# Pairwise dot products of 27 features: a two-tile TensorE loop that reads a staged tile

## The diff under test

TensorE's loop body now holds two tiles instead of four: an outer loop over the four supers and an inner one that runs twice for each. Its transposes read one buffer, `stage`, instead of the slot of the tile. GpSimd copies each tile from 1 on into `stage`, in two halves (14 and 13 features); a half may be overwritten when TensorE has transposed the same half of the tile before. SyncE may load a new tile into a slot when GpSimd has staged the old one and its store has landed. Tile 0 is loaded in four pieces and tile 1 in two. The last super's pairs leave by GpSimd like the others, and the last tile's last product copies are shared between VectorE and ScalarE.

```diff
+        stage = sb("stage", [P, feats, dim])
...
-                    sp.wait_ge(tr_filled, filled(tr_fill(t, units - 1)))
+                    if t == 0:
+                        sp.wait_ge(tr_filled, filled(tr_fill(t, units - 1)))
+                    else:
+                        for h in range(2):
+                            sp.wait_ge(staged[h], t)
...
-            for u in (units - 2, units - 1):
-                wait_fill_copied(sp, turn_fill(supers - 1, u))
-            sp.dma_start(pairs_out(supers - 1), pairs[(supers - 1) % 2][:]).then_inc(last_pairs_stored, 16)
...
+            def stage_half(t, h):
+                wait_tile(pool, t, h)
+                if t >= 2:
+                    pool.wait_ge(tr_filled, filled(tr_fill(t - 1, per_half * (h + 1) - 1)))
+                f0, f1 = half_cut[h], half_cut[h + 1]
+                nc.gpsimd.tensor_copy(stage[:, f0:f1, :], tile_x[t % slots][:, f0:f1, :]).then_inc(staged[h], 1)
...
+            for t in range(1, tiles):
+                stage_half(t, 0)
+                s, at = divmod(t - 2, SUPER)
+                if s >= 1 and at == 0:
+                    store_super(s - 1)
+                stage_half(t, 1)
+            store_super(supers - 1)
...
-            with pe.Fori(0, rounds) as r:
-                with pe.Fori(0, 2) as p:
-                    i = r * 2 + p
-                    for m in range(SUPER):
+            with pe.Fori(0, supers) as i:
+                with pe.Fori(0, SUPER // 2) as h:
+                    for m in range(2):
                         for g in range(gram_units):
-                            with pe.If(p == 0):
-                                transpose_next(m + 1, m, g, r, i)
-                            with pe.Else():
-                                if m + 1 < SUPER:
-                                    transpose_next(SUPER + m + 1, m, g, r, i)
-                                else:
-                                    with pe.If(r == 0):
-                                        transpose_next(0, m, g, r, i)
+                            if m == 0:
+                                transpose_next(m, g, i, h)
+                            else:
+                                with pe.If(i * 2 + h != 2 * supers - 1):
+                                    transpose_next(m, g, i, h)
...
+            def copy_last_blocks(t, u):
+                t0 = (t % SUPER) * groups + u * gram_unit
+                if u == me:
+                    eng.wait_ge(gram_filled, gram_units * t + u + 1)
+                    copy(gram[0:used, t0:t0 + gram_unit, :],
+                         gram_ps[u][0:used, :, firsts:half_cols]).then_inc(block_copied[u], 1)
+                eng.wait_ge(block_copied[u], t + 1)
+                p0 = HALF_ROW * me
+                copy(gram[p0:p0 + firsts, t0:t0 + gram_unit, :],
+                     gram_ps[u][p0:p0 + firsts, :, 0:firsts]).then_inc(last_copied, 1)
```

More of the change, by code:

```diff
@@ L42, in build @@
     half_cut = [0, tr_cut[units // 2], feats]
+    per_half = units // 2
     turn_cut = [(firsts * u + units - 1) // units for u in range(units + 1)]
@@ L64, in build @@
         consts_ready = sem("consts_ready")
-        first_half = [sem(f"first_half{h}") for h in range(2)]
+        tile0_part = [sem(f"tile0_part{u}") for u in range(units)]
+        tile1_half = [sem(f"tile1_half{h}") for h in range(2)]
         x_loaded = [sem(f"x_loaded{s}") for s in range(slots)]
+        staged = [sem(f"staged{h}") for h in range(2)]
         x_stored = [sem(f"x_stored{s}") for s in range(slots)]
@@ L72, in build @@
         gram_copied = [sem(f"gram_copied{s}") for s in range(2)]
+        last_copied = sem("last_copied")
         block_copied = [sem(f"block_copied{n}") for n in range(2)]
@@ L76, in build @@
         steered = sem("steered")
-        last_pairs_stored = sem("last_pairs_stored")
         def pass_fill(m, u):
@@ L102, in rows, with wait_tile @@
             return ap[bass.ds(t * P, P)]
+        def wait_tile(eng, t, h):
+            if t == 0:
+                for u in range(per_half * h, per_half * (h + 1)):
+                    eng.wait_ge(tile0_part[u], 16)
+            elif t == 1:
+                eng.wait_ge(tile1_half[h], 16)
+            else:
+                eng.wait_ge(x_loaded[t % slots], 16 * (t // slots + (1 if t % slots > 1 else 0)))
         def pairs_out(s):
@@ L113, in load, with wait_loaded @@
                 sp.dma_start(tile_x[t % slots][:], rows(x, t)).then_inc(x_loaded[t % slots], 16)
+            def wait_loaded(t):
+                wait_tile(sp, t, 0)
+                if t < 2:
+                    wait_tile(sp, t, 1)
             def store(t):
-                if t == 0:
-                    for h in range(2):
-                        sp.wait_ge(first_half[h], 16)
-                else:
-                    sp.wait_ge(x_loaded[t % slots], 16 * (t // slots) + (0 if t % slots == 0 else 16))
+                wait_loaded(t)
                 dst = rows(out, t)[:, 0:flat].rearrange("p (f d) -> p f d", f=feats)
                 sp.dma_start(dst, tile_x[t % slots][:]).then_inc(x_stored[t % slots], 16)
+            for u in range(units):
+                f0, f1 = tr_cut[u], tr_cut[u + 1]
+                sp.dma_start(tile_x[0][:, f0:f1, :], x[0:P, f0:f1, :]).then_inc(tile0_part[u], 16)
             for h in range(2):
                 f0, f1 = half_cut[h], half_cut[h + 1]
-                sp.dma_start(tile_x[0][:, f0:f1, :], x[0:P, f0:f1, :]).then_inc(first_half[h], 16)
-            for t in range(1, slots):
+                sp.dma_start(tile_x[1][:, f0:f1, :], x[P:2 * P, f0:f1, :]).then_inc(tile1_half[h], 16)
+            for t in range(2, slots):
                 load(t)
@@ L137, in _ @@
                 store(t)
-            for u in (units - 2, units - 1):
-                wait_fill_copied(sp, turn_fill(supers - 1, u))
-            sp.dma_start(pairs_out(supers - 1), pairs[(supers - 1) % 2][:]).then_inc(last_pairs_stored, 16)
             for s in range(2):
-                sp.wait_ge(pairs_stored[s], 32 * (supers // 2 - s))
-            sp.wait_ge(steered, 16 * 2 * (supers - 1))
-            sp.wait_ge(last_pairs_stored, 16)
+                sp.wait_ge(pairs_stored[s], 32 * (supers // 2))
+            sp.wait_ge(steered, 16 * 2 * supers)
             for s in range(slots):
@@ L163, in _, with store_super @@
             most = P - P // 16
-            for s in range(supers - 1):
+            def stage_half(t, h):
[4 more added lines that the diff above has]
+                nc.gpsimd.tensor_copy(stage[:, f0:f1, :], tile_x[t % slots][:, f0:f1, :]).then_inc(staged[h], 1)
+            def store_super(s):
                 steer(2 * s, FIRST_ENGINE)
@@ L170, in _, with wait_slot_free, transpose_unit, transpose_next @@
                 store_pairs(s, most, P)
+            for t in range(1, tiles):
[5 more added lines that the diff above has]
+            store_super(supers - 1)
         @block.tensor
         def _(pe):
-            def wait_slot_free(fill, i=0):
-                pe.wait_ge(tr_copied[fill % 2], fills * i + 2 * (fill // 2))
-            def transpose_unit(slot, u, fill, i=0):
+            def wait_slot_free(fill, before=0):
+                pe.wait_ge(tr_copied[fill % 2], before + 2 * (fill // 2))
+            def transpose_unit(src, u, fill, before=0):
                 if fill >= 2:
-                    wait_slot_free(fill, i)
+                    wait_slot_free(fill, before)
                 for half, (f0, f1) in enumerate(halves(u)):
                     for f in range(f0, f1):
-                        last = nc.tensor.transpose(tr_ps[fill % 2][:, half, f - f0, :], tile_x[slot][:, f, :], ident[:])
+                        last = nc.tensor.transpose(tr_ps[fill % 2][:, half, f - f0, :], src[:, f, :], ident[:])
                 last.then_inc(tr_filled, 1)
-            def transpose_next(slot, m, g, r, i):
-                if g == 0:
-                    pe.wait_ge(x_loaded[slot], 16 if slot == 0 else 16 * r + 16)
+            def transpose_next(m, g, i, h):
+                pe.wait_ge(staged[g], SUPER * i + 2 * h + m + 1)
                 for u in (2 * g, 2 * g + 1):
-                    transpose_unit(slot, u, units + pass_fill(m, u), i)
-            def gram_products(m, g, i):
+                    later = 12 if m == 0 and g == 0 else 8
+                    transpose_unit(stage, u, units + pass_fill(m, u), fills * i + later * h)
+            def gram_products(m, g, i, h):
                 if g == 0:
@@ L198, in gram_products @@
                         fill = (units + pass_fill(m - 1, u)) if m > 0 else u
-                        pe.wait_ge(tr_copied[fill % 2], fills * i + 2 * (fill // 2 + 1))
-                pe.wait_ge(gram_copied[g], SUPER * i + m + 1)
+                        pe.wait_ge(tr_copied[fill % 2], fills * i + (8 if m > 0 else 12) * h + 2 * (fill // 2 + 1))
+                pe.wait_ge(gram_copied[g], SUPER * i + 2 * h + m + 1)
                 for q in range(gram_unit):
```

(63 more changed lines are left out.)

## The computation

```python
# r_embeddings: (2048, 27, 128) float32
interactions = jnp.einsum('bfd,bgd->bfg', embeddings, embeddings)
flat_interactions = interactions[:, _TRIU_I, _TRIU_J]      # triu_indices(27, k=1): 351 pairs
flat_embeddings = embeddings.reshape(B, -1)
y = jnp.concatenate([flat_embeddings, flat_interactions], axis=1)   # (2048, 3456 + 351)
```

## The kernel as it stood

| what | value |
|---|---|
| time, median of 3 runs (lowest, highest) | 152.22 us (151.26, 153.01) |
| profiled execution: its own time, its span | 152.66 us, 150.9 us |
| TensorE busy, matmuls | 126.4 us, 84% of the span |
| VectorE, ScalarE busy | 73.7 us, 70.3 us |
| GpSimd busy | 8.2 us |
| GpSimd, one DMA issue, mean | 703 ns (pairs), 647 ns (small transfers) |
| DMA moved | 59.63 MB, mean 395 GB/s |
| queue of SyncE, share of 16 engines | 91.4% |
| instruction queues, packets | 6 (0.10 MB) and 3 (0.02 MB) |
| chain that ended last | PE 76%, DMA 7%, issue 6%, ACT 4%, DVE 2% |

### One profiled run, no edit

The page is one execution under the profiler, slowest core; times in us unless marked ns, Lnnn a source line. Parts: engine busy times, 40 slices in busy tenths (PEclk is TensorE's granted clock), DMA queues, the critical chain, the costliest instruction groups (busy, mean ns, idle before and its releaser), DMA issues.

```text
span 150.9 us, 5821 instructions
## 1 busy us (share of the span) xinstructions
PE 126.4 (84%) x2584; PEld 116.5 (77%) x2584; DVE 73.7 (49%) x178; ACT 70.3 (47%) x153; POOL 8.2 (5%) x18
## 2 busy tenths in 40 slices
PE   0387875978499899999998999999998999999660
PEld 0376765867398789998997899999888999988550
DVE  4053716227027357466564663746646656374320
ACT  3064342453163824665657437366565264734510
POOL 3000000000000015000000060000000500000000
PEclk9999999999779999999999999999999999999867
DMA  5999999999999999999999999999999999999705
GB/s 150 422 436 425 426 433 419 430 429 320 425 422 418 422 429 415 422 428 426 429 422 422 418 429 410 439 427 429 422 429 422 422 412 393 416 409 425 319 32 191
DMA packets 6201, 59.63 MB, mean 395 GB/s; under 512 B 913, under 2 KB 1449, under 8 KB 2224
## 3 DMA queue, kind: packets, MB, share of 16 engines
q1 hardware_dynamic: 5280, 57.34, 91.4%
q0 software_dynamic: 912, 2.16, 3.8%
HBM read 28.31 MB, written 31.19 MB: 394 GB/s over the span
## 4 chain that ended last, share of the span: by engine, by line
PE 76%; DMA 7%; issue 6%; ACT 4%; DVE 2%; SPq 1%; DVEq 0%
PE gram_ps L205 37%; PE tr_ps L183 31%; PE tr_ps L218 8%; DMA tile_x<-in_x_dram 7%; DVE pairs L287 2%; ACT gram L270 2%; ACT gram L265 1%; ACT xT L256 1%; SPq L126 1%; DVEq L46 0%; DVEq L280 0%
## 5 line engine op out<-in xcount | busy, mean ns | idle before, releaser
L183 PE MATMUL tr_ps<-ident,tile_x 128*128 128x128 f32 x432 | 57.0, 285 | 10.6 <-DMA tile_x<-in_x_dram 7.4
L205 PE MATMUL gram_ps<-xT 128*53 128x52 f32 x2048 | 58.1, 215 | 5.8 <-issue 5.8
L205 PEld LDWEIGHTS gram_ps<-xT 128*53 128x53 f32 x2048 | 53.7, 129 | 11.2 <-issue 10.9
L183 PEld LDWEIGHTS tr_ps<-ident,tile_x 128*128 128x128 f32 x432 | 49.3, 146 | 13.1 <-issue 11.5
L256 ACT COPY xT<-tr_ps 128x512 f32<-128x512 f32 x64 | 39.5, 640 | 39.4 <-PE tr_ps L183 38.6
L256 DVE COPY xT<-tr_ps 128x384 f32<-128x384 f32 x64 | 34.5, 558 | 40.3 <-PE tr_ps L183 38.0
L265 DVE COPY gram<-gram_ps 117x416 f32<-117x416 f32 x16 | 9.5, 592 | 21.6 <-PE gram_ps L205 21.6
L265 ACT COPY gram<-gram_ps 117x416 f32<-117x416 f32 x16 | 8.1, 505 | 25.1 <-PE gram_ps L205 25.1
L270 DVE COPY gram<-gram_ps 26x416 f32<-26x416 f32 x32 | 18.7, 584 | 0.8
L218 PE MATMUL tr_ps<-ident,gram 117*128 117x117 f32 x104 | 15.1, 301 | 2.8 <-ACT gram L270 1.7
L218 PEld LDWEIGHTS tr_ps<-ident,gram 117*128 117x128 f32 x104 | 13.4, 209 | 4.4 <-issue 1.8
(11 more groups left out here) (2 smaller groups left out, 0.2 us busy)
## 6 DMA issues: line engine op xcount, KB each, us to landing
out_dram<-tile_x SPq DMA_DIRECT2D x16, 1728.0 KB, 34.9
tile_x<-in_x_dram SPq DMA_DIRECT2D x15, 1728.0 KB, 18.4
out_dram<-pairs POOLq DMA_DIRECT2D x3, 658.1 KB, 12.2
tile_x<-in_x_dram SPq DMA_DIRECT2D x1, 896.0 KB, 5.2
tile_x<-in_x_dram SPq DMA_DIRECT2D x1, 832.0 KB, 6.8
out_dram<-pairs SPq DMA_DIRECT2D x1, 702.0 KB, 4.1
out_dram<-pairs POOLq DMA_DIRECT2D x3, 43.9 KB, 13.4
steer_to<-in_x_dram POOLq DMA_DIRECT2D x3, 0.2 KB, 13.6
```

What stands on the lines that cost most here:

```text
L183: last = nc.tensor.transpose(tr_ps[fill % 2][:, half, f - f0, :], tile_x[slot][:, f, :], ident[:])
L205: last = nc.tensor.matmul(gram_ps[g][HALF_ROW * h:HALF_ROW * h + half_rows, q, 0:half_cols], two.rearrange("p b f -> p (b f)")[:, 1:HALF * ...
```

## Forecast, written ahead of the run

TensorE was taken to bound the kernel where the change acts, with DMA close behind. Terms -5.1 + 2.2 - 0.2 - 0.5 + 1.0 = -2.6 us, taken as -2.2, gave 150.0 us, range 147.0 to 153.2.

## Measured

New time over old: 1.0116, so slower.

The changed kernel takes 154.53 us (median of 6 runs, 153.03 to 155.16), the kernel before 152.68 us (6 runs, 151.26 to 153.50): ratio 1.0116, 95% interval 1.0066 to 1.0166, so it is slower by about 1.2%. The ratios and intervals in this document are estimates from the runs in the faster of two states, so they need not be the quotient of the two medians beside them, which are of all runs. The profiled execution took 154.61 us, with a span of 152.8 us; before, the span was 150.9 us.

A forecast was written before the change was run, and what follows sets the result against it.

The forecast's parts named there:

- the gain from the shorter loop: TensorE's first pass: halving the loop body drops the last two stops and the slow transposes, saving 5.1 us.
- four more jumps: TensorE's inner loop adds four jumps back to its head, 2.6 us at most, taken as 2.2 us lost.
- GpSimd's copies hide: Staging copies on GpSimd take 1.5 to 2.7 us a half tile, within the 3.3 us TensorE needs for it.
- The rival in which they take 4.0 us a half and pace every tile: GpSimd's copies and DMA issues pace every tile, kernel takes 155 us; slower by over 1% was given 0.18.
- tile 1 in halves: At the start, loading tile 1 in two halves gains about 0.2 us.
- the split of the last copies: In the tail, splitting the last copies saves 0.5 us.
- taken as -2.2 since DMA leaves little room: Whole kernel: summed change of -2.6 us cut to -2.2, as the DMA engines carry their own bytes until about 142 us.
- plus 1.0: In the tail, the last pairs need three GpSimd issues of 0.65 to 0.7 us, adding 1.0 us.

## Looking back

### Why the prediction was wrong

**The outcome in short.** Two things decided it. What the change gains on TensorE is worth next to nothing here, because the DMA engines set the end: with the last pairs put back on SyncE and all else changed, the kernel took 152.61 us against 152.28, ratio 1.0003 (interval 0.9949 to 1.0056); with a stretch in which TensorE waits for a load taken out as well, so that the last copies ended 9.4 us earlier than in the old kernel (136.7 against 146.1), the ratio was still 0.9980 (0.9950 to 1.0009). And sending the last pairs by GpSimd in two transfers costs what is left: with it the ratio is 1.0116, and put alone into the old kernel it made that slower by 1.7% (1.0168, interval 1.0092 to 1.0243).

**Right in direction, too small in size: the gain from the shorter loop.** The prediction read four stops in TensorE's first pass as instructions that arrive late, expected the first two to stay, and gave the shorter loop 5.1 us, less 2.2 us for four more jumps. The trace of the old kernel has an instruction packet of 16 KB in flight at 17.6, 24.1, 30.1 and 37.6 us, beside the stops at 18.4, 24.9, 31.5 and 37.0, which last 7.3 us together. Of six such packets three are left, and of the stops one of 0.46 us. This bears the reading out without proving it; why the first two stops went as well, though packets are in flight at 17.7 and 24.2 us in the changed kernel too, is not shown. The transposes of tile 5 begin at 41.57 us instead of 49.45, 7.9 us early. The four inner jumps cost 0.04 to 0.12 us each in the chain, 0.3 us together and not 2.2.

On jumps, the Trainium skill ("Runtime: NRT & Kernel Launch", section "Instruction fetch mechanics") says that a taken branch whose target lies outside a window of two pages forces a fetch before execution goes on. This trace does not agree: no 16 KB packet comes after 43.8 us, though the loop jumps back for five more passes of two tiles each. That the loop's code is longer than two such packets is a reading: three were fetched while its first three passes ran.

**Mostly right: GpSimd's copies hide.** They take 1.69 and 1.58 us a half against the forecast 1.5 to 2.7. The rival in which they take 4.0 us a half and pace every tile falls; that its 155 us lies near the measured 154.53 is chance. But the copy shows where a load comes just in time. TensorE's waits for GpSimd, 7.1 us in two places, are waits for tiles 1 and 12, and of each the last 1.8 to 1.9 us, 3.8 us together, passed after the load had landed, with the copy. The forecast put that at nothing. The two small terms came out: tile 1 in halves let its transposes begin 0.25 us earlier (0.2 forecast), though at the lower clock, 3.13 us for fourteen instead of 1.74; and the split of the last copies saved 0.4 us (0.5 forecast) between the last products and the last turn.

**Wrong: the step "taken as -2.2 since DMA leaves little room".** The prediction saw the DMA engines done at about 142 us, so that TensorE could gain a few microseconds before the two met. But 141.7 us is where the first of the 16 parts of the old kernel's last store of x landed; the last part landed at 145.6 us, just as TensorE ended (145.6). There was next to no room. The DMA engines ran at full share before and after. TensorE 7.9 us ahead meant that it needed tile 12 at 96.7 us, before its load had landed at 99.2 us; in the old kernel that load landed at 96.9 us and the tile's transposes began at 104.4. TensorE stood idle for 4.4 us and then worked at the lower clock, 1.2 GHz, for two groups, 1.5 + 1.3 us more. That gave back 7.2 of the 7.9 us.

What this idle stretch cost in the end is shown by two kernels. With the order of SyncE's loads and stores altered so that tile 12 came in time, TensorE ran through and the last copies ended 7.5 us earlier; the time went from 1.0116 to 1.0046 of the old kernel (154.53 to 153.15 us). With that order, and with the last pairs on SyncE as well, pairs that were ready 6.2 us earlier brought 1.0003 to 0.9980 (152.61 to 151.42 us). So the idle stretch has a part in the slowdown as long as GpSimd sends the last pairs, but of 7.5 us no more than 1.4 us reaches the end, and of 6.2 us no more than 1.2: the end of the stores limits the rest. The last part of the last store of x landed between 147.0 and 149.8 us in all kernels with the new loop, and the last pairs landed 0.7 to 2.8 us behind it. In the old kernel it landed at 145.6, and the last pairs, issued at 146.2, then had the DMA engines to themselves.

**Wrong: the term "plus 1.0" for the tail.** It measured 4.0 us: from the last copy to the end 8.8 us instead of 4.8. The forecast counted three issues in a row and let the transfers land as fast as SyncE's. Most of the 4.0 us is the backlog that the new loop's early pairs meet: from the last copy to the end it is 8.0 us even with SyncE's single transfer, which took 7.3 us to land instead of 4.1. The rest belongs to GpSimd's two transfers: the first is issued 0.6 us after the last copy, the second 1.26 us after the first, and that second one, 43.9 KB, lands 2.2 us after the first one's 658.1 KB. In the old kernel, with no backlog, they alone lengthened this tail by 2.4 us (7.2 against 4.8); the two costs overlap and do not add up. With one GpSimd transfer of 128 partitions in place of the two, and without the small transfers ahead of them, the ratio was 1.0005 (0.9960 to 1.0051), the same as SyncE's within the intervals. So the split with its small transfers costs, and by how much GpSimd's queue alone is worse than SyncE's could not be told.

The Trainium skill ("DMA: Bandwidth & Descriptors", section "Rules for kernel authors") advises one transfer of 128 partitions over two to disjoint halves of the partitions, as both run on the same engines. For this tail, where the two had 120 and 8 partitions, the runs agree: 1.0005 with one against 1.0116 with two.

**Left open.** Why the last store of x is complete 2.6 us later with the new loop even when SyncE carries the last pairs (148.2 against 145.6) was not isolated. The DMA engines moved 402 GB/s from 80 to 100 us there, against 424. The traces show one thing at that place: the pairs of tiles 4 to 7 travelled from 84 to 96 us, beside stores of x, whose packets of 13,824 bytes took 569 ns on the mean from 80 to 90 us; in the old kernel these pairs travelled from 91 to 101 us, beside loads, and the packets took 524 ns from 80 to 90 us and 518 ns from 90 to 100. That is a coincidence in time; whether the earlier pairs, GpSimd's copies or the earlier loads cause the delay, no run tells. The ratios 1.0116 and 1.0003 come from two sets of runs, each set against the old kernel beside it.

### What to carry to other kernels

When DMA is busy for the whole span, price a saving on another engine at the place where the last transfers drain: ask when the last part of the last transfer lands, not when the engine or the first part is done. A faster engine also moves its need for the next load forward, so look up when each load lands before counting the gain. And in the tail, where nothing covers a transfer, send one transfer in one issue.

### What the runs showed of the hardware that was not expected

The 16 parts of one transfer drift apart: the first part of the last store of x landed at 142.4 us and the last at 149.1 us in the changed kernel (141.7 and 145.6 before).

GpSimd's packets of 4,212 bytes took longer in the last pairs than in the earlier ones, and it is not shown why. Sent as two transfers they took 266 ns on the mean, both in the old kernel with GpSimd's last pairs, where nothing else was in flight, and in the changed kernel, where stores of x still ran; the earlier pairs of the same two runs took 167 to 203 ns. As one transfer of 128 partitions the last pairs took 185 ns.
